# A four-layer fp32 block on one core: the order of work around the projection, and the channel sums of the second half of three layers

## The edit

- DVE takes the reciprocal root of the second chunk (groups 2 to 4) itself; POOL keeps the third. POOL scales groups 5, 6, 7 in each triangle, DVE the others. DVE keeps z of groups 0, 3, 5, 7, ACT the others.
- PE starts projecting after z of group 0 is turned; the next group is turned between the two halves of the second set of each group. The projection's matmuls keep their order. ACT takes gate 0 before it centres and squares the last group; DVE takes operands 0 to 3 around the last chunk's sums.
- The 20 matmuls per triangle that summed channels on PE are gone. POOL adds up the product's groups 0 to 3 (three additions of 512 columns), DVE sums the remaining groups and all squares in units of two or one groups.
- PE turns the spread after the fourth output group rather than after the eighth, adds the constant to groups 0 to 2 there, and to the others as each is mixed. ACT keeps the turned spread in between its strips.

```diff
...
 TAPS = 9
 POOL_NORMED = (2, 4, 6, 7)
 CHUNKS = ((0, 2), (2, 5), (5, 8))
-POOL_SCALED = {0: (3, 4, 5, 6, 7), 1: (5, 6, 7), 3: (3, 4, 5, 6, 7)}
-Z_VECTOR = (0, 1, 2, 4, 6)
+POOL_SCALED = {0: (5, 6, 7), 1: (5, 6, 7), 3: (5, 6, 7)}
+Z_VECTOR = (0, 3, 5, 7)
 MOMENTS_LAG = 6
 GATE_VECTOR = {0: 0, 1: 1, 3: 1}
 POOL_ADDED = (3, 5, 7)
-SUMMED = 3
-SUM_BANK = 3
+UNITS = ((0, 2), (2, 4), (4, 6), (6, 7), (7, 8))
+POOL_SUMMED = 4
+SPREAD_AT = 3
 LAST = GROUPS - 1
-CONST_ORDER = (0, 2, 4, 6, 1, 3, 5, 7)
+CONST_ORDER = (0, 2, 1, 3, 4, 5, 6, 7)
 GATES = 3 * CH
 PROJ = GATES + 2 * CH
 SET_ROWS = 4
...
+        tri_acc = by_row(group(tri_strip, LAST), SPG)
...
-                for k, (first, end) in enumerate(CHUNKS[1:], 1):
+                for k, (first, end) in enumerate(CHUNKS[2:], 1):
                     at = slice(first * RPG, end * RPG)
                     y, v, w = rstd[:, at], var[:, at], newton[:, at]
                     pool.wait_ge(s["guess_ready"], k)
...
                 if n == 0:
                     make_band()
+                kept = by_row(tri[:, :])
+                pool.wait_ge(s["tri_kept"], 2)
+                link(pool.tensor_tensor(tri_acc, kept[:, :, 0:SPG], kept[:, :, SPG:2 * SPG], ALU.add))
+                for g in range(2, POOL_SUMMED):
+                    pool.wait_ge(s["tri_kept"], g + 1)
+                    link(pool.tensor_tensor(tri_acc, tri_acc, kept[:, :, g * SPG:(g + 1) * SPG], ALU.add))
+                pool.sem_inc(tri_summed, 1)
                 pool.wait_ge(rstd_out, TRIANGLES.index(n) + 1)
                 with pool.Fori(GATE_VECTOR[n], GROUPS) as g:
...
                 act.wait_ge(s["centred"], 1)
                 act.activation(group(square, 0), ps[:, 0, :], ACT.Square).then_inc(s["squared"], 1)
-                centre_and_square(1, GROUPS)
+                centre_and_square(1, GROUPS - 1)
+                gate(0)
+                centre_and_square(GROUPS - 1, GROUPS)
                 if n == 0:
                     act.wait_ge(params_loaded[2], 16)
                     unfold(1)
-                keep_z(0)
-                for g in range(GROUPS):
+                gate(1)
+                keep_z(1)
+                gate(2)
+                gate(3)
+                for g in range(1, GROUPS):
                     gate(SPS * g)
+                    gate(SPS * g + 1)
+                    gate(SPS * g + 2)
                     if g + 1 < GROUPS:
                         keep_z(g + 1)
-                    for t in range(SPS * g + 1, SPS * (g + 1)):
-                        gate(t)
+                    gate(SPS * g + 3)
                 if n == 0:
                     keep_weights(1)
...
                         last = act.activation(kept, src, f)
                     last.then_inc(s["tri_kept"], 1)
-                with act.Fori(0, GROUPS) as g:
-                    act.wait_ge(s["tri_turned"], g + 1)
-                    act.activation(group(tri_strip, g), ps[:, g, :], ACT.Copy).then_inc(s["tri_strips"], 1)
+                def keep_tri_strips(first, end):
+                    with act.Fori(first, end) as g:
+                        act.wait_ge(s["tri_turned"], g + 1)
+                        act.activation(group(tri_strip, g), ps[:, g, :], ACT.Copy).then_inc(s["tri_strips"], 1)
+                keep_tri_strips(0, SPREAD_AT + 1)
                 act.wait_ge(spread_flipped, TRIANGLES.index(n) + 1)
                 act.activation(spread_turned[:, :], bank(LAST, SIDE), ACT.Copy).then_inc(spread_kept, 1)
+                keep_tri_strips(SPREAD_AT + 1, GROUPS)
             keep_strips(0)
             triangle(0)
...
                 def position_norm(k):
                     at = slice(CHUNKS[k][0] * RPG, CHUNKS[k][1] * RPG)
                     link(dve.tensor_scalar(var[:, at], sums[:, at], 1.0 / CH, EPS, ALU.mult, ALU.add))
-                    if k == 0:
+                    if k < 2:
                         rsqrt(rstd[:, at], var[:, at], newton[:, at])
                     else:
                         rsqrt_guess(rstd[:, at], var[:, at]).then_inc(s["guess_ready"], 1)
...
                 def scale(g):
                     if g in POOL_SCALED[n]:
                         return
-                    chunk = sum(g >= end for _, end in CHUNKS)
-                    if chunk:
-                        dve.wait_ge(s["rstd_ready"], chunk)
                     if g == 0:
                         r = rstd[:, 0:RPG].unsqueeze(2).to_broadcast([128, RPG, CH])
                         dve.tensor_tensor(by_row(group(centred, 0)), by_row(ps[:, 0, :]), r, ALU.mult).then_inc(s["scaled"], 1)
...
                 position_norm(0)
                 scale(0)
                 scale(1)
+                keep_z(0)
                 position_sums(1)
                 position_norm(1)
-                keep_z(0)
-                keep_z(1)
+                operands(0)
                 scale(2)
+                operands(1)
+                operands(2)
                 position_sums(2)
                 position_norm(2)
-                for g in range(GROUPS):
+                operands(3)
+                for g in range(1, GROUPS):
                     operands(SPS * g)
+                    if g + 2 < GROUPS:
+                        scale(g + 2)
                     operands(SPS * g + 1)
-                    if g + 2 < GROUPS:
-                        keep_z(g + 2)
                     operands(SPS * g + 2)
-                    if g + 3 < GROUPS:
-                        scale(g + 3)
+                    if g + 1 < GROUPS:
+                        keep_z(g + 1)
                     operands(SPS * g + 3)
                 if n == 0:
                     with dve.Fori(0, GROUPS // 2) as u:
...
                     dve.wait_ge(s["operands"], SETS)
                     mask_operands(dve, GROUPS - 1, 0).then_inc(masked_last, 1)
                 def part(i):
-                    return part_sums[:, i * SIDE:(i + 1) * SIDE]
-                def sum_channels(source, first, end, i):
+                    return part_sums[:, i * SIDE:(i + 1) * SIDE].unsqueeze(2)
+                def sum_channels(source, k, half):
+                    first, end = UNITS[k]
                     src = by_row(source[:, :])[:, :, first * SPG:end * SPG]
-                    return dve.tensor_reduce(part(i).unsqueeze(2), src, AX.X, ALU.add)
-                early = GROUPS - 3
-                for g in range(early):
-                    dve.wait_ge(s["tri_kept"], g + 1)
-                    last = sum_channels(tri_square, g, g + 1, g)
-                    if g < SUMMED:
-                        last = sum_channels(tri, g, g + 1, GROUPS + g)
-                link(last)
-                def add_parts(out, first, end):
-                    parts = part_sums[:, first * SIDE:end * SIDE].rearrange("p (i r) -> p r i", r=SIDE)
-                    return dve.tensor_reduce(out.unsqueeze(2), parts, AX.X, ALU.add)
+                    return dve.tensor_reduce(part(half * len(UNITS) + k), src, AX.X, ALU.add)
                 sum_, sum_sq = sums[:, 0:SIDE], sums[:, SIDE:2 * SIDE]
-                add_parts(sum_, GROUPS, GROUPS + SUMMED)
-                link(add_parts(sum_sq, 0, early))
-                for g in range(early, GROUPS - 1):
-                    dve.wait_ge(s["tri_kept"], g + 1)
-                    last = sum_channels(tri_square, g, g + 1, g)
-                link(last)
-                for g in range(early, GROUPS - 1):
-                    link(dve.tensor_tensor(sum_sq, sum_sq, part(g), ALU.add))
-                dve.wait_ge(s["tri_kept"], GROUPS)
-                link(sum_channels(tri_square, GROUPS - 1, GROUPS, GROUPS - 1))
-                dve.wait_ge(tri_summed, TRIANGLES.index(n) + 1)
-                dve.scalar_tensor_tensor(sum_, ps[:, SUM_BANK, 0:SIDE], 1.0, sum_, ALU.mult, ALU.add)\
-                   .then_inc(tri_sum_kept, 1)
-                link(dve.tensor_tensor(sum_sq, sum_sq, part(GROUPS - 1), ALU.add))
-                dve.tensor_tensor(sum_, sum_, sum_, ALU.mult)
-                link(dve.tensor_scalar(sum_sq, sum_sq, 1.0 / CH, EPS, ALU.mult, ALU.add))
-                link(dve.scalar_tensor_tensor(var[:, :], sum_, -1.0 / CH ** 2, sum_sq, ALU.mult, ALU.add))
-                link(dve.tensor_scalar(var[:, :], var[:, :], EPS, None, ALU.max))
+                by_half = part_sums[:, :].rearrange("p (h i r) -> p h r i", h=2, r=SIDE)
+                both = sums[:, :].rearrange("p (h r) -> p h r", h=2)
+                for k, (_, end) in enumerate(UNITS):
+                    dve.wait_ge(s["tri_kept"], end)
+                    last = sum_channels(tri_square, k, 1)
+                    if end > POOL_SUMMED:
+                        last = sum_channels(tri, k, 0)
+                    if k == 2:
+                        dve.wait_ge(tri_summed, TRIANGLES.index(n) + 1)
+                        for i in range(2):
+                            last = dve.tensor_reduce(part(i), tri_acc[:, :, 2 * i:2 * i + 2], AX.X, ALU.add)
```

(85 more changed lines are left out.)

## The computation

```python
def triangle(z):                                   # z: x, normed per channel over the whole grid
    zn = layernorm(z) * w + b                      # over the 32 channels of a position
    a  = sigmoid(zn @ Wga + bga) * (zn @ Wla + bla)
    b_ = sigmoid(zn @ Wgb + bgb) * (zn @ Wlb + blb)
    k  = einsum('bimc,bmjc->bijc', a, b_)          # 32 products of 128 x 128 matrices, one per channel
    return sigmoid(zn @ Wgo + bgo) * (layernorm(k) @ Wlo + blo)

x = x + L0(_gn(x)); x = x + L1(_gn(x)); x = x + L2(_gn(x)); x = x + L3(_gn(x))
```

## Baseline

| what | value |
| --- | --- |
| device time, median of 3 (lowest to highest) | 357.84 us (357.66 to 359.82) |
| the profiled execution's own time | 359.99 us |
| its span in the profile | 358.2 us |
| PE, PEld busy | 303.8 us (85%), 254.0 us (71%) |
| DVE, ACT, POOL busy | 215.2 us (60%), 151.9 us (42%), 149.4 us (42%) |
| chain that ended last, by engine | PE 62%, DVE 19%, POOL 9%, issue 5% |
| chain, by line | PE L929 (projection) 23%, L968 (product) 7%, L976 (sums on PE) 4% |
| L929, 768 matmul records | 89.3 us busy, mean 487 ns |
| L491 gate on ACT, x96 | mean 493 ns |
| L684 operands on DVE, x96 | mean 422 ns |
| L720 sum of 512 columns over channels on DVE, x24 | mean 681 ns |
| L675 keep_z on DVE, x15 | mean 687 ns |
| granted TensorE clock, mean | 0.795 |

### Profiler output for the unedited kernel

How to read it: one execution, slowest core, us unless ns; L and a number is a source line. 1 busy time by engine, 2 the same in 40 slices (tenths; PEclk the granted TensorE clock), 3 DMA queues, 4 the chain that set the end, 5 groups by cost and what they waited for, 6 DMA issues and landing times.

```text
span 358.2 us, 6189 instructions
## 1 busy us (share of the span) xinstructions
PE 303.8 (85%) x2177; PEld 254.0 (71%) x2177; DVE 215.2 (60%) x539; ACT 151.9 (42%) x305; POOL 149.4 (42%) x212
## 2 busy tenths in 40 slices
PE   3794899999998893999999867988879399999990
PEld 3694688899966682888899646943468287889960
DVE  1786533438739884543397495358979443338836
ACT  3455244538325171444383253244628143348320
POOL 2045881000285315944603760099922770000185
PEclk9988555569996995555699999999989755559996
DMA  7200000000000000000000000000000000000006
GB/s 248 107 3 0 3 1 2 0 2 0 2 0 0 3 0 2 0 2 0 2 0 3 0 2 1 0 2 0 1 1 2 2 0 0 2 2 0 3 0 234
DMA packets 2762, 5.63 MB, mean 16 GB/s; under 512 B 304, under 2 KB 432, under 8 KB 2736
## 3 DMA queue, kind: packets, MB, share of 16 engines
q1 hardware_dynamic: 2448, 4.76, 3.7%
q10 hardware_dynamic: 288, 0.51, 0.5%
HBM read 3.18 MB, written 2.10 MB: 15 GB/s over the span
## 4 chain that ended last, share of the span: by engine, by line
PE 62%; DVE 19%; POOL 9%; issue 5%; ACT 2%; DMA 2%; POOLq 0%; ACTq 0%; DVEq 0%; SPq 0%
PE ps L929 23%; PE ps L968 7%; PE ps L992 5%; PE ps L915 5%; PE ps L976 4%; DVE sums L649 4%; PE ps L876 3%; DVE stats L608 3%; DVE ab L774 3%; PE ps L986 3%; PE ps L1062 2%; PE ps L998 2%; POOL strip_raw L438 2%; PE ps L903 2%; DMA x<-x_grid 2%
## 5 line engine op out<-in xcount | busy, mean ns | idle before, releaser
L929 PE MATMUL ps<-w_folded,square 32*128 32x160 f32 x768 | 89.3, 487 | 18.7 <-DVE ab L684 17.0
L929 PEld LDWEIGHTS ps<-w_folded,square 32*128 32x128 f32 x768 | 74.8, 307 | 31.4 <-DVE ab L684 21.6
L491 ACT ACTIVATE gates<-ps 128x384 f32<-128x384 f32 x96 | 44.3, 493 | 81.0 <-PE ps L929 81.0
L400 POOL TENSOR_TENSOR ab<-gates,rstd x22 | 29.2, 1371 | 101.3 <-DVEq L756 101.3
L684 DVE TENSOR_TENSOR ab<-ps,gates 128x256 f32<-128x256 f32 x96 | 39.0, 422 | 44.3 <-ACT gates L491 44.3
L774 DVE TENSOR_TENSOR ab<-ps,ab 128x512 f32<-128x512 f32 x24 | 16.0, 679 | 20.4 <-PE ps L998 20.4
L864 PE MATMUL ps<-params,x 128*128 128x128 f32 x96 | 18.8, 347 | 10.3 <-DMA params<-params_dram 4.5
L992 PE MATMUL ps<-w_out_folded,strip_raw 128*128 128x128 f32 x192 | 26.0, 278 | 1.1 <-ACT strip_raw L529 1.1
L992 PEld LDWEIGHTS ps<-w_out_folded,strip_raw 128*128 128x128 f32 x192 | 23.3, 192 | 4.1 <-issue 2.3
L876 PE MATMUL ps<-params 128*128 128x256 f32 x86 | 26.1, 452 | 0.0
L608 DVE BATCH_NORM_STATS2 stats<-strip_raw 128x6 f32<-128x512 f32 x32 | 20.4, 677 | 9.0 <-ACT strip_raw L473 9.0
(11 more groups left out here) (150 smaller groups left out, 544.9 us busy)
## 6 DMA issues: line engine op xcount, KB each, us to landing
x<-x_grid SPq DMA_DIRECT2D x8, 256.0 KB, 6.1
x_new_grid<-x SPq DMA_DIRECT2D x8, 256.0 KB, 2.0
params<-params_dram SPq DMA_DIRECT2D x1, 553.0 KB, 7.1
params<-params_dram ACTq DMA_DIRECT2D x1, 438.5 KB, 5.7
params<-params_dram ACTq DMA_DIRECT2D x1, 64.0 KB, 3.7
```

Of the source, the lines that this page charges most:

```text
L400: pool.tensor_tensor(by_set(group(gate_rstd, g)), gate, r, ALU.mult).then_inc(s["gate_scaled"], 1)
L491: act.activation(dst, src[:, 0:GATES, :, :], ACT.Sigmoid).then_inc(s["gated"], 1)
L929: last = pe.matmul(ps[:, set_bank(t) + b, k * PROJ:(k + 1) * PROJ], strip(z_strips, 2 * pair + k)[rows, :], w_folded[rows, :], start=True, ...
```

## Forecast, written ahead of the run

PE was to pace the head and POOL's gate products the tail; gains of 2.4 and 3.4 us, 5.8 us in each of three triangles, 17.4 us, gave 340.4 us, with bubbles 341 us, range 333 to 350 us.

## On the chip

Run time went up by 9.4%.

The kernel takes 392.37 us (median of 4 runs, 391.45 to 394.55) where the kernel before takes 358.04 us on the same chip: ratio 1.094, 95% interval 1.089 to 1.099. It is slower by 34 us. The forecast was 341 us. A ratio with its interval is taken from the runs in the faster of a kernel's two states, so it can differ a little from the ratio of the medians, which are over all runs.

What follows compares the result with a forecast made beforehand.

Steps and rivals of the forecast that it cites:

- the constants no longer wait for all eight groups: Tail: DVE's outputs begin near 100 instead of 103.75 us, then POOL's 10.00 us of gate products pace them.
- The wait of 4 us: Tail: PE stands some 4 us before the spread, because DVE's root comes about 2 us later.
- the far case: Tail wait halves TensorE's clock, POOL delays DVE's root 3 us, head's gain is lost: 362 us; slower by over 1%: 0.03.
- The gain of 2.4 us at the head: Head of each triangle: PE begins its seventh set at 39.1 instead of 41.5 us.
- this pace stays: Head: matmuls keep their order, so PE's 3.85 us for about four sets and 1.04 us per turned group stay.
- The gain of 3.4 us at the tail: Tail of each triangle: the moments end near 114.4 instead of 117.8 us.
- Two terms: Tail: PE starts turning at 89.0 instead of 91.4 us; DVE's root comes at 98 instead of 96 us.
- The gate products: Tail: POOL's 10.00 us of them pace DVE's outputs to about 108.4 us; POOL's three additions end at 112.2 us.
- taking the sums off TensorE brings no gain of its own: Tail: removing 4.47 us of sums on PE brings no such gain, as turning starts when ACT is done.

Runs made afterwards that it cites:

- after: The kernel with the whole change, against the kernel before: 392.37 us, ratio 1.094; its profiled run spans 389.6 us.
- the second half alone: The changed kernel's tail (sums off TensorE, early spread, lone constants) with the first half as before the change: 387.68 us, one run.
- the kernel with the late spread: The changed kernel with spread turned and constants added after all mixing, POOL's sums in their own buffer: 357.07 us, ratio 0.990 to the kernel before.

## Review

### Why the forecast was wrong

**The main cause.** The kernel became 34 us slower because TensorE now stands idle 4.6 us in the middle of the second half, waiting for the spread (the turned root that the constants need), its granted clock falls from 1.00 to 0.50 there, and the constants issued singly afterwards keep it low for 16 to 20 us in each of three triangles. With the wait filled by ten useless matmuls and nothing else changed the clock stayed at 1.00 and the stretch from the first product to the last moments of layer 0 fell from 48.8 to 40.9 us (38.0 before the change), the kernel to 365 us (median of runs from 361 to 371 us); with the constants cut from 512 to 64 columns the stretch fell to 38.8 us and the kernel to 358 us, though the clock still fell in layer 0, for about 6 us; with the spread and the constants put back behind all mixing it took 357 us. The Trainium skill, "TensorE: Matmul & The Clock Gate", Part 1, says that the array runs at 1.2 GHz after it has been idle and at 2.4 GHz after sustained activity. The trace agrees with the first half: the windows go from 1.00 to 0.61 to 0.50 across the wait. It doesn't agree with the second: TensorE was busy in all of every window from 98 to 110 us and the clock stayed at 0.50; it was back at about 112 us.

**The step that failed first: that the constants no longer wait for all eight groups, so that DVE's outputs begin near 100 us and POOL's gate products pace them.** The wait of 4 us was foreseen and measured 4.56 us, but the sum went on as if TensorE came out of it at full speed. In fact DVE's first output of layer 0 began 22.5 us after the first product matmul (24.0 us before the change, 20.2 us by the forecast), five of the eight outputs waited for a constant, the last constant ended at 117.6 us, 11.5 us after POOL's last gate product, and TensorE set the pace. The clock's fall stood in the prediction only as the far case, in which the moments end 1.5 us later and the kernel takes 362 us; measured, the stretch grew by 10.8 to 12.0 us in each triangle.

**The constants were taken at their old price.** Nothing in the sum changed for them, though the change took them out of their order. The constant of group g sits in quarter g // 2 of the 128 rows, and the old order 0, 2, 4, 6 put four quarters behind each other: seven constants took 2.08 us together. Issued between matmuls of 128 rows, one takes 1.05 us at full clock and 2.00 us at half. The Trainium skill, the same page, Part 3 on packing small matmuls, states that four K = 32, N = 512 matmuls in different row groups ran 3.07 times as fast packed as apart. Here it was 7 x 1.05 / 2.08 = 3.5 times. This is why the kernel with the wait filled keeps tails of 40 to 42 us: a group costs 2.53 us on TensorE there (99.87 to 102.40 from one lone constant to the next) against 0.44 us of turning and 0.89 us of mixing per group before, with all eight constants behind them in 3.1 us. With the wait filled and the constants cut as well, the stretch of layer 0 fell on from 40.9 to 37.1 us.

**The gain of 2.4 us at the head: the earlier start was right, "this pace stays" was not.** In layer 1 the seventh set began 19.1 us after the first centring matmul instead of 22.0, so 2.9 us were won. But a group's z is now turned only two and a half sets ahead of the set that needs it, and TensorE waits for it in every group. The chain of after in layer 1:

```profile
151.22 1.44 PE ps L931 x12
152.65 1.04 PE ps L923 x4
153.70 1.41 PE ps L931 x16
...
156.07 0.61 DVE square L691
156.72 1.44 PE ps L931 x12
...
161.66 1.44 PE ps L931 x12
```

A pair of groups takes 10.44 us (151.22 to 161.66) where it took 2 x 4.90 us, so 0.32 us a group, or 2.2 us over seven groups: most of the gain is given back on the way, and at the end of the projection 0.2 us are left. The heads of layers 1 and 3 changed by +0.3 and -0.1 us. Layer 0 kept 3.4 us, with the clock near full for some of its groups (0.94 and 0.92 in the windows from 50 to 58 us, where it was 0.50 before). With this head alone in the kernel before, and the clock at 0.50 for the same groups, it kept 1.1 us (58.7 against 59.8 us), so the rest goes with the clock and not with the order. Over all runs with the new head it took 56.4 to 58.7 us in layer 0, 51.6 to 55.2 in layer 1, 49.6 to 52.7 in layer 3; the shorter ones have the clock at 1.00 for some 7 us of the projection, and why it rises in some runs stays open.

**The gain of 3.4 us at the tail isn't there even without the clock's fall and with short constants.** Two terms were right: turning began 9.2 us after the first product matmul instead of 11.6 us, and the root came 2.3 us later than before. The gate products were mis-sized. They took 10.00 us while DVE was idle for most of them, and 11.8 us once DVE's outputs ran beside them; DVE's additions to x took 1.13 to 1.18 us beside POOL and 0.68 us without. POOL's own three additions, 4.2 us, follow only then. With the clock held by the ten matmuls and the constants cut to 64 columns, this chain ends 35.0 us after the first product matmul, and the moments at 37.1 us, where 34.6 us was forecast. The Trainium skill, "SBUF — State Buffer", section "Who interferes with whom", says that VectorE and GpSimd share a pair of ports under an exclusive lock, and that a VectorE instruction with two SBUF inputs contends for it with a GpSimd instruction that reads SBUF. The trace agrees: in that run the additions to x, with two SBUF inputs, took 1.13 to 1.18 us instead of 0.68 us, while the outputs, with one input in PSUM, stayed at 0.68 us. With the spread and the constants put back, one addition of 0.68 us also ran beside POOL, between others of 1.17 us.

**That taking the sums off TensorE brings no gain of its own** was right: with 20 matmuls fewer per triangle (4.47 us), and the spread and the constants in their old place, the stretch took 37.8 us against 38.0 us in layer 0.

### What to carry to other kernels

Work that is moved ahead on an engine's program also moves its wait ahead: put it where its input is already there, or fill the wait, and count the clock after the wait as part of its price. The matmuls on 32 rows ran packed and lost that when matmuls of 128 rows stood between them, so price such matmuls anew when their order changes. A gain that starts two engines side by side instead of one after the other has to be priced with both running.

### What the runs showed of the hardware

- A wait of 4.55 to 4.57 us on TensorE took the granted clock to 0.50 each time; after has three of them. Two shorter waits in the same place did not by themselves: after 2.92 us in layer 1 with short constants the clock stayed at 1.00, and after 3.21 us in layer 1 with the second half alone it was still full when the spread was turned (0.33 us) and fell during the first three constants (3.17 us for six records, against 1.98 us at full clock). How fast it came back depended on what ran next: some 16 us with constants of 512 columns between the mixing matmuls, about 6 us with 64 columns.
- In the projection, of 32-row matmuls with a few turnings between, the clock before the change was 0.50 from 37.5 to 72 us with TensorE busy 34.46 of 34.50 us. With the changed head, which leaves gaps, it was at 1.00 for stretches in some layers and runs and not in others. The page of the kernel with the late spread shows it:

```profile
PEclk9989567579996995585889969999969758559995
```

Its head of layer 1 is the slices with 8 after the second group of 9s, and took 51.7 us; after had 5 there and took 55.2 us. What lets the clock up in one run and not in another wasn't found; it is the reason why that kernel's runs spread from 352.78 to 361.75 us, and why the ratio of 0.990 can't be read as a gain of the new order alone.
